# Attention output: weighted values split by queries, row sums spread by a ones matmul, one projection per image

**Trace summary.** The page is one execution under the profiler, slowest core; times in us unless marked ns, Lnnn a source line. Parts: engine busy times, 40 slices in busy tenths (PEclk is TensorE's granted clock), DMA queues, the critical chain, the costliest instruction groups (busy, mean ns, idle before and its releaser), DMA issues.

```text
span 3769.4 us, 47026 instructions
## 1 busy us (share of the span) xinstructions
PE 3466.1 (92%) x14110; PEld 1279.6 (34%) x14110; DVE 2684.9 (71%) x3994; ACT 1576.0 (42%) x1895; POOL 1977.6 (52%) x948
## 2 busy tenths in 40 slices
PE   5999899999998999999989999999899977768695
PEld 3333233343332333433323334333233322323245
DVE  6777577757776777677767776777677776996854
ACT  3444444454444444544444445444444443343250
POOL 1666366636664666466646663666466662451300
PEclk9999999999999999999999999999999989989897
DMA  2000000000000000000000000000000030000002
GB/s 107 1 0 0 1 1 0 0 1 1 0 0 1 0 0 0 1 1 0 0 1 1 0 0 1 0 0 0 1 1 0 0 46 1 0 0 9 0 1 89
DMA packets 6296, 24.62 MB, mean 7 GB/s; under 512 B 704, under 2 KB 2368, under 8 KB 4160
## 3 DMA queue, kind: packets, MB, share of 16 engines
q1 hardware_dynamic: 6208, 23.47, 2.1%
HBM read 15.08 MB, written 8.39 MB: 6 GB/s over the span
## 4 chain that ended last, share of the span: by engine, by line
PE 82%; DVE 9%; issue 6%; ACT 2%; DVEq 1%; POOL 0%; DMA 0%; SPq 0%; ACTq 0%; POOLq 0%
PE pvo L1538 27%; PE mx L1515 13%; PE st L1530 13%; PE st L1531 12%; PE misc L1561 3%; DVE arena L910 2%; PE st L1478 2%; PE st L1641 2%; PE misc L1553 1%; PE pvo L1496 1%; PE misc L1546 1%; DVE arena L898 1%; PE mx L1790 1%; DVE arena L1094 1%; PE mx L1751 1%
## 5 line engine op out<-in xcount | busy, mean ns | idle before, releaser
L646 ACT ACTIVATE arena<-st 128x1024 f32<-128x1024 f32 x1024 | 1047.9, 1023 | 1508.0 <-PE st L1531 1387.9
L567 POOL TENSOR_TENSOR arena<-arena 128x1024 f32<-128x1024 f32 x640 | 1504.5, 2351 | 328.9 <-ACT arena L646 322.8
L910 DVE TENSOR_REDUCE arena<-mx 128x1 f32<-128x512 f32 x2048 | 1348.8, 687 | 428.5 <-PE mx L1515 422.1
L1538 PE MATMUL pvo<-arena 128*64 128x512 f32 x4096 | 1107.0, 619 | 4.6 <-DVE arena L876 4.5
L1530 PE MATMUL st<-arena 128*128 (+1 forms) x2048 | 786.9, 384 | 6.2 <-ACT arena L630 6.2
L1531 PE MATMUL st<-arena 128*128 (+1 forms) x2048 | 783.3, 382 | 0.0
L1515 PE MATMUL mx<-arena 128*128 128x512 bf16 x2048 | 727.2, 386 | 49.5 <-DVE arena L910 43.8
L563 POOL TENSOR_TENSOR arena<-arena 128x1024 f32<-128x1024 f32 x64 | 150.4, 2350 | 684.2 <-ACT arena L646 684.2
L1515 PEld LDWEIGHTS mx<-arena 128*128 (+1 forms) x2048 | 174.9, 99 | 736.2 <-DVE arena L910 575.1
L1530 PEld LDWEIGHTS st<-arena 128*128 128x128 bf16 x2048 | 201.7, 98 | 468.8 <-issue 300.5
L931 DVE TENSOR_TENSOR arena<-arena 128x1024 f32<-128x1024 f32 x192 | 240.5, 1253 | 166.5 <-ACT arena L646 165.1
(11 more groups left out here) (247 smaller groups left out, 2421.2 us busy)
## 6 DMA issues: line engine op xcount, KB each, us to landing
X<-in_x SPq DMA_DIRECT2D x8, 1024.0 KB, 12.3
out<-X SPq DMA_DIRECT2D x8, 1024.0 KB, 9.2
arena<-in_rel_table SPq DMA_DIRECT2D x8, 364.5 KB, 20.0
arena<-in_w_qkv_t SPq DMA_DIRECT2D x1, 768.0 KB, 11.9
arena<-in_w_proj_t SPq DMA_DIRECT2D x3, 256.0 KB, 13.4
arena<-in_w_t SPq DMA_DIRECT2D x1, 768.0 KB, 4.5
arena<-in_w_out_t SPq DMA_DIRECT2D x1, 256.0 KB, 5.1
arena<-in_k_norm SPq DMA_DIRECT2D x1, 256.0 KB, 9.3
```

Source lines behind the costliest of these rows:

```text
L567: pool.tensor_tensor(acc_pool[:, :, :], acc_pool[:, :, :], prob[:, j % NBUF, :, :], ALU.add).then_inc(pool_sums, 1)
L646: act.activation(prob[:, j % NBUF, :, :], st[j % 2][:, :, :], ACT.Exp, scale=SCALE0).then_inc(exp_done, 1)
L910: dve.tensor_reduce(part_max[:, u % SUBS, u // SUBS:u // SUBS + 1], mx[u % 2][:, :], AX.X, ALU.max).then_inc(mx_free, 1)
L1538: last = pe.matmul(pvo[c * DH:(c + 1) * DH, :], v_sb[:, 2 * j + c, h * DH:(h + 1) * DH], prob[:, j % NBUF, c, :], start=(j == 0), stop=(j ...
```

**Old kernel.**

| | before |
|---|---|
| median of 3 runs | 3773.13 us (3772.67 to 3774.56) |
| profiled execution: its own time, span | 3771.21 us, 3769.4 us |
| TensorE matmul (PE) busy | 3466.1 us, 92% |
| VectorE (DVE) busy | 2684.9 us, 71% |
| GpSimd (POOL) busy | 1977.6 us, 52% |
| ScalarE (ACT) busy | 1576.0 us, 42% |
| share of the chain that ended last | PE 82%, DVE 9%, issue 6%, ACT 2% |
| PE busy of 580 to 600 and of 700 to 750 us | 20.00 of 20.00, 50.00 of 50.00 us |
| granted TensorE clock in those stretches | 1.00, 1.00 |
| PE busy of 3037 to 3060 us | 9.89 of 23.00 us |

**Task.**

```python
qkv = jnp.einsum('oc,bct->bot', w_qkv, xn) + b_qkv[None, :, None]
q, k, v = jnp.split(qkv.reshape(b * NH, 3 * ch, t), 3, axis=1)
w = jnp.einsum('bct,bcs->bts', q * scale, k * scale)
w = jax.nn.softmax(w.astype(jnp.float32), axis=-1).astype(qkv.dtype)
a = jnp.einsum('bts,bcs->bct', w, v).reshape(b, c, t)
h = jnp.einsum('oc,bct->bot', w_proj, a) + b_proj[None, :, None]
return (xf + h).reshape(b, c, *spatial)
```

**Patch.** The weighted values are split by queries: both key halves are added up in the same rows, and the first 64 partitions hold queries 0 to 255 of a tile, the others 256 to 511. `pvo` and `o_raw` are thus 256 columns wide. The row sums go through one matmul with ones, and VectorE inverts the spread sums, 128 x 256 in two pieces. The normalised outputs of all heads stay in `O` (in the place of `Y`), and a new `outputs` at the end of an image projects them all with `wproj` and adds them and the bias to `X`. `Y`, `wp_head` and `wproj2`, with their loads and their work on GpSimd, are gone.

```diff
 # tensor engine
-            last = pe.matmul(pvo[c * DH:(c + 1) * DH, :], v_sb[:, 2 * j + c, h * DH:(h + 1) * DH], prob[:, j % NBUF, c, :],
-                             start=(j == 0), stop=(j == NPAIR - 1))
+            for half in range(2):
+                last = pe.matmul(pvo[half * DH:(half + 1) * DH, 0:QB], v_sb[:, 2 * j + c, h * DH:(h + 1) * DH],
+                                 prob[:, j % NBUF, c, half * QB:(half + 1) * QB],
+                                 start=(j == 0 and c == 0), stop=(j == NPAIR - 1 and c == 1))
-    def turn_total(g):          # 4 matmuls a tile
-    def spread_inverse(g):      # 4 matmuls a tile
-    def project(g, m):          # 2 matmuls a tile, 512 columns each
+    def spread_total(g):
+        pe.wait_ge(total_ready, g + 1)
+        for half in range(2):
+            last = pe.matmul(misc[half * DH:(half + 1) * DH, 0:QB], ones[:, 0:DH],
+                             total[:, half * QB:(half + 1) * QB], start=True, stop=True)
+        last.then_inc(total_spread, 1)
+    def project(b, n):
+        i, m = n // KT, n % KT
+        if n >= PROJ_BANKS:
+            pe.wait_ge(y_added, b * N_PROJ + n + 1 - PROJ_BANKS)
+        for k in range(KT):
+            last = pe.matmul(bank[n % PROJ_BANKS][:, :], wproj[:, k, m * P:(m + 1) * P],
+                             O[:, k, i * TB:(i + 1) * TB], start=(k == 0), stop=(k == KT - 1))
+        last.then_inc(proj_ready, 1)
+    def outputs(b):             # 16 projections, after the last tile of an image
+        g = (b + 1) * NH * NTB - 1
+        weighted_values(g, NPAIR - 1, (NH - 1) % V_HEADS)
+        for n in range(N_PROJ):
+            if n == SUM_AT:
+                spread_total(g)
...
+            project(b, n)
     def prepare(b, hh, tail):
+        if b > 0 and not tail:
+            pe.wait_ge(y_added, b * N_PROJ)
 # vector engine
-        dve.reciprocal(inv_cols[:, :], misc[:, 0:SUBS]).then_inc(inv_ready, 1)
+        cols = slice(piece * PIECE, (piece + 1) * PIECE)        # 128 columns, in slots 3 and 4
+        dve.reciprocal(inv[:, cols], misc[:, cols]).then_inc(inv_ready, 1)
-        dve.tensor_tensor(o_norm[:, :], o_raw[:, :], misc[:, :], ALU.mult).then_inc(o_norm_ready, 1)
+        for half in range(2):                                   # in slot 5
+            src = slice(half * DH, (half + 1) * DH)
+            dve.tensor_tensor(O[rows, h // 2, ds(tb * TB + half * QB, QB)], o_raw[src, :], inv[src, :],
+                              ALU.mult).then_inc(o_norm_ready, 1)
-        dve.tensor_tensor(to[:, m, ds(tb * TB, TB)], misc[:, :], y, ALU.add).then_inc(y_added, 1)
+        dve.scalar_tensor_tensor(xx, bank[n % PROJ_BANKS][:, :], b_out[:, b, m:m + 1], xx, ALU.add,
+                                 ALU.add).then_inc(y_added, 1)  # 16 an image, in outputs
```

More of the change, by code:

```diff
@@ L57 @@
 assert TURN_SLOT <= NPAIR - 2
-SUM_SLOT, INV_SLOT = 2, 3
-PROJ_SLOTS = (5, 7)
+SUM_SLOT, INV_SLOTS, NORM_SLOT = 2, (3, 4), 5
+QB = TB // 2
+PIECE = QB // len(INV_SLOTS)
+N_PROJ = NTB * KT
+PROJ_BANKS = 4
+SUM_AT = 4
 LO_ROW = 32
@@ L71 @@
 TAIL_AT = 1
-assert max(PROJ_SLOTS) < TURN_SLOT
+assert NORM_SLOT < TURN_SLOT
 HEADS1, RS = 8, 16
@@ L171, in build @@
         late = carver(0, ARENA_WORDS)
-        Y = early([P, KT, HW])
+        O = early([P, KT, HW])
         q_hh = early([P, HW], BF16)
@@ L184, in build @@
         total = early([P, TB])
-        inv_cols = early([P, SUBS])
-        o_raw = early([P, TB])
-        o_norm = early([P, TB])
+        inv = early([P, QB])
+        o_raw = early([P, QB])
         wqkv = early([P, KT, NH * QKV])
         wproj = early([P, KT, C])
-        wproj2 = early([P, NH, C])
         w_head = early([P, KT, 2 * DH])
         w_v = early([P, KT, 2 * DH])
-        wp_head = early([P, C])
         b_head = early([P, 1])
@@ L199, in build @@
         b_v = early([P, KT])
-        b_out = early([P, KT])
+        b_out = early([P, B, KT])
         part_max = early([P, SUBS, NTB])
@@ L305, in build @@
         b_out_ready = sem("b_out_ready")
-        y_init = sem("y_init")
         head_w_ready = sem("head_w_ready")
-        head_wp_ready = sem("head_wp_ready")
         qk_ready = sem("qk_ready")
@@ L329, in build @@
         total_ready = sem("total_ready")
-        total_turned = sem("total_turned")
+        total_spread = sem("total_spread")
         inv_ready = sem("inv_ready")
-        inv_spread = sem("inv_spread")
         o_copied = sem("o_copied")
@@ L455, in _ @@
                     sp.dma_start(wproj[:, :, :], w_proj_t.rearrange("(k p) o -> p k o", p=P)).then_inc(weights_loaded, 16)
-                    for half in range(2):
-                        sp.dma_start(wproj2[half * DH:(half + 1) * DH, :, :],
-                                     w_proj_t.rearrange("(h d) o -> d h o", d=DH)).then_inc(weights_loaded, 16)
             def load_weights():
@@ L571, in sums @@
                                    ALU.add).then_inc(pool_total_ready, 1)
[L573 to L586, removed]
+            with pool.Fori(0, B * NH * NTB) as g:
+                sums(g)
             pool.wait_ge(layer0_done, B)
@@ L633, in copy_out @@
                 def copy_out(g):
+                    act.wait_ge(o_norm_ready, g * 2 + 2)
                     act.wait_ge(pv_done, pvs(g, NPAIR - 1))
-                    act.activation(o_raw[:, :], pvo[:, :], ACT.Copy).then_inc(o_copied, 1)
+                    act.activation(o_raw[:, :], pvo[:, 0:QB], ACT.Copy).then_inc(o_copied, 1)
                 def step(g, tb, tail, turn, norm=False):
@@ L671, in attention_layer @@
                         hh = b * NH + h
-                        prepare(hh, tail=hh > 0)
+                        prepare(hh, tail=h > 0)
                         steps(hh, norm=hh == NH - 1)
-                copy_out(B * NH * NTB - 1)
+                    copy_out((b + 1) * NH * NTB - 1)
             def later_layers():
@@ L815, in attention_layer @@
                 dve.sem_inc(mx_free, 2)
+                dve.sem_inc(o_norm_ready, 2)
                 dve.sem_inc(dve_sums, DVE_PAIRS)
-                dve.sem_inc(y_added, KT)
                 dve.memset(q_lm[0:DH, :], 0.0)
@@ L869, in out_bias, with prepare @@
                     dve.wait_ge(out_bias_ready, b + 1)
-                    dve.tensor_tensor(b_out[:, :], misc[:, 24:24 + KT], col("b_proj", 0, KT), ALU.add).then_inc(b_out_ready, 1)
+                    dve.tensor_tensor(b_out[:, b, :], misc[:, 24:24 + KT], col("b_proj", 0, KT), ALU.add).then_inc(b_out_ready, 1)
                     dve.wait_ge(b_out_ready, b + 1)
-                def prepare(hh, h, tail, to):
+                def prepare(hh, h, tail):
                     dve.tensor_copy(b_head[:, :], b_qk[:, h:h + 1])
@@ L900, in prepare @@
                         if tail and i == TAIL_AT:
-                            invert(g_last)
+                            for piece in range(len(INV_SLOTS)):
+                                invert(g_last, piece)
                         if tail and i == TAIL_AT + 1:
-                            normalise(g_last)
-                        if tail and 0 <= i - TAIL_AT - 2 < KT:
-                            add_out(g_last, NTB - 1, i - TAIL_AT - 2, to)
+                            normalise(g_last, h - 1, NTB - 1)
                     row_max(hh * NTB)
@@ L940, in all_sums, with invert, normalise, add_out @@
                     dve.tensor_tensor(total[:, :], total[:, :], pool_total[:, :], ALU.add).then_inc(total_ready, 1)
-                def invert(g):
-                    dve.wait_ge(total_turned, g + 1)
-                    dve.reciprocal(inv_cols[:, :], misc[:, 0:SUBS]).then_inc(inv_ready, 1)
-                def normalise(g):
-                    dve.wait_ge(o_copied, g + 2)
-                    dve.wait_ge(inv_spread, g + 1)
-                    dve.tensor_tensor(o_norm[:, :], o_raw[:, :], misc[:, :], ALU.mult).then_inc(o_norm_ready, 1)
-                def add_out(g, tb, m, to):
-                    dve.wait_ge(proj_ready, g * KT + (m + 1))
-                    y = Y[:, m, ds(tb * TB, TB)]
-                    dve.tensor_tensor(to[:, m, ds(tb * TB, TB)], misc[:, :], y, ALU.add).then_inc(y_added, 1)
-                def step(g, tb, tail, turn, to, spare=None):
+                def invert(g, piece):
+                    dve.wait_ge(total_spread, g + 1)
+                    cols = slice(piece * PIECE, (piece + 1) * PIECE)
+                    dve.reciprocal(inv[:, cols], misc[:, cols]).then_inc(inv_ready, 1)
+                def normalise(g, h, tb):
+                    dve.wait_ge(o_copied, g + 2)
+                    dve.wait_ge(inv_ready, g * len(INV_SLOTS) + len(INV_SLOTS))
+                    rows = slice(h % 2 * DH, (h % 2 + 1) * DH)
+                    for half in range(2):
+                        src = slice(half * DH, (half + 1) * DH)
+                        dve.tensor_tensor(O[rows, h // 2, ds(tb * TB + half * QB, QB)], o_raw[src, :], inv[src, :],
```

(95 more changed lines are left out.)

**After the run.** New time over old: 1.0477, so slower.

The changed kernel takes 3954.01 us (median of 4 runs, 3953.41 to 3955.20) against 3773.85 us before (4 runs as well): ratio 1.0477, 95% interval 1.0459 to 1.0495. It is 180 us slower where 87 us less were forecast.

The account below looks back on a forecast made before the run. TensorE was taken as the bound in layer 0, busy all the time inside tiles, with 82% of the chain. Sum: -215 + 35 + 30 + 15 + 38 + 10 = -87 us, giving 3686 us, 3635 to 3770 us eight times in ten.

Parts of the forecast that it names:

- 3.4 us of TensorE's work: Per tile TensorE loses the sums' turn, two projections and the inverse's spread: 3.4 us, about 215 us over 63 tiles.
- VectorE's added work: Slots 3 to 5 overflow with inverse pieces beside row maxima; TensorE waits about 0.8 us in 48 tiles: 38 us.
- the work taken from TensorE: In layer 0, what leaves TensorE's stream is saved in full, about 215 us over 63 tiles whose tail lies there.
- get back 0.55: Spread of the sums on TensorE: two matmuls of 256 columns, about 0.55 us a tile, 35 us in all.
- the weighted values would cost almost nothing more: Weighted values on TensorE: as many columns, twice the records with half the columns; given 10 us on 1107 us.
- The path feared most: Four extra records and weight loads in each of 1,024 pairs, unhidden at 0.10 us: 415 us added, near 4,100 us.
- the projections at the image ends: 64 matmuls, 27 us an image, stand alone: image 0 pays about 30 us with restart, image 1 some 15 net.
- an inverse of 128 columns: On VectorE one piece takes about 0.95 us, beside three row maxima of 687 ns in a slot of about 2.6 us.

**Why the prediction was wrong.**

The forecast was 3686 us: 3.4 us of TensorE's work leave each tile, little comes back, and VectorE delays TensorE only slightly. The kernel took 3954.0 us.

**Main cause.** The normalising multiply on VectorE, two pieces of 64 x 256 a tile, now reads both operands from SBUF (before, the inverse came from PSUM), and it stands in the part of the tile where GpSimd adds the exponentials, 2.35 us an add, two SBUF operands as well. It waits until an add ends: 1875 ns on average against 0.42 us alone. The multiply of before stood beside such adds too, 56 times of 64, and never took more than 690 ns. In one tile of the changed kernel two multiplies in a row cost 4.24 us, VectorE takes no row maxima meanwhile, and TensorE, with two `mx` buffers, stops for 3.47 us and then loses 1.56 us more at the lower clock. Moving the inverse into PSUM, with the waits that this asks for, brought the multiply to 417 ns, a tile from 45.11 to 40.13 us and the kernel from 3954.0 to 3716.1 us. Leaving the operands and moving the multiply behind GpSimd's adds gave 474 ns and 3700.6 us. Operands and coincidence are thus both needed for the slow multiply.

The Trainium skill, "SBUF — State Buffer", section "Who interferes with whom", says that a VectorE instruction with two SBUF inputs contends with a GpSimd instruction that reads SBUF, that the port pair the two engines share is an exclusive lock, and that the order of issue decides which of them is blocked. The trace agrees: all 112 multiplies that met a running add ended 0.28 us behind it, and with one input in PSUM two of them ran through an add in 0.87 us.

**The step that failed.** The sum gave VectorE's added work, in three of a tile's 16 key-pair slots, 38 us: 0.8 us of TensorE's time in each of 48 tiles. It worked this out from the inverses and the row maxima alone; the multiply that follows them has no price in it, and neither has what GpSimd does then. By the other terms a tile should take 42.22 (before) - 3.4 (work gone) + 0.55 (work added) = 39.4 us; it took 45.1, so this term is 5.7 us a tile, 275 us in all. The trace of the kernel before already held a sign of the price, in an instruction that seems too small to matter. VectorE there:

```profile
703.19 0.18 DVE L919 CAST arena<-arena 128x4 bf16<-128x4 f32 x1
703.40 2.27 DVE L921 TENSOR_TENSOR arena<-arena 128x4 bf16<-128x4 f32 x1
```

and GpSimd:

```profile
703.28 2.36 POOL L567 TENSOR_TENSOR arena<-arena 128x1024 f32<-128x1024 f32 x1 [0.27 <-ACT arena L646]
```

Four columns in 2.27 us, from just after an add begins to just after it ends at 705.64, while the one-operand cast beside it takes 0.18 us. The same operation took 2.2 to 2.3 us in all 56 places where an add was running, and 0.18 us in the 8 where none was. Read together, these lines were a warning for every new VectorE operation with two SBUF operands beside such an add.

A smaller step failed too. The sum counted the work taken from TensorE as saved in the six turns between the heads of an image as well, where two tails lie in each: 34 us. These turns became 9 us longer instead. TensorE was not the only bound there: it stood idle for 4.8 to 12.0 us of each turn already before the change. With short inverses and the operand in PSUM a turn still took 82.5 us, against 83.0 before; what else holds it stays open.

**What held, point by point.**
- That TensorE would be freed of 3.4 us a tile and get back 0.55: the spread of the sums took 0.54 us (701.96 to 702.50), and without the long multiplies a tile took 40.13 us (inverse in PSUM) or 39.65 us (multiply moved behind the adds) against 42.22 before. This holds inside heads, not in the turns between them.
- That the weighted values would cost almost nothing more in twice the records: eight records of 256 columns take 1.08 us from start to end, as four of 512 columns did, and 1.02 us to the next start, against 1.01 before. The path feared most, unhidden extra weight loads with a time near 4,100 us, did not occur.
- That the projections at the image ends would cost about 30 and 15 us: their 64 records an image (the forecast calls them matmuls) run at 0.43 us each (20.87 us for 48); the turn between the images took 120.8 us instead of 92.9, 28 us more, and what follows the last copy of row maxima 16 us more (786.8 against 770.9).
- That an inverse of 128 columns takes about 0.95 us: 943 ns. Its effect inside a tile was over-rated: with the inverse in PSUM, cutting it to 4 columns took only 0.3 us off a tile (40.13 to 39.81), not 0.8.

Where the time came from, by stretches of the two traces: 48 tiles of 2.89 us make +139 us; the turns between heads of one image +9, between the images +28, the end +16; the first tiles of heads -2 and the start -6 (two weight loads and the initialisation of `Y` are gone there; no run separates them). That is +184 us, the difference of the spans.

**What to carry to other kernels.**

Price a small VectorE operation by where its operands lie and by what GpSimd does at that moment, not by its size: with one input in SBUF instead of PSUM the same multiply took more than four times as long (1875 against 417 ns). Look in the trace for an instruction that is far too long for its shape, such as the 128 x 4 operation of 2 us here; it tells what a new instruction in its neighbourhood may pay. A wait on a two-buffer hand-over to TensorE can be paid a second time through the clock: here 3.47 us of standing still were followed by a loss of 1.56 us. Work taken from an engine is saved only where that engine sets the pace: inside the tiles, where TensorE was busy throughout before, but not in the turns between heads.

**What the runs showed of the hardware.**

- Two waiting multiplies in a row did not share one wait. GpSimd's next add began at 713.49 us, just ahead of the second multiply at 713.52, and the second waited for that add too.
- Halving the columns of f32 matmuls on 64 of the array's columns, and doubling their number, cost no time: 1.08 us for 8 records against 1.08 us for 4, with weight loads for each.
- In the tile shown, TensorE stopped for 3.47 us after a stretch at a granted clock of 1.00. Over the 4.9 us that begin 0.8 us before the end of the stop the clock was 0.65 on average, and then 1.00 again. Inside the 48 tiles the mean clock was 0.955, and 1.00 with the inverse in PSUM; over the whole kernel 0.939 and 0.961.
- A VectorE multiply with one input in SBUF and one in PSUM was not slowed by GpSimd's adds: 402 to 425 ns in the 112 cases that began inside an add, 414 to 427 ns in the 16 that did not.
